# Sums of squares packed through DRAM, and Newton's steps moved as one block in VectorE's order

## What was changed

`sumsq` is stored to DRAM (four blocks of 8 rows) and read back as `packed`, 32 rows x 512 columns laid out over 128 partitions x 128 columns. The guess and Newton's steps run on `packed`, all eight in a row: in steady iterations at place 2 of slot 6, behind the take of h 1, instead of a guess right after ss 2 and seven steps scattered over slots 5 and 6. The inverse norms are stored as 32 rows. In the first phase they come behind the third take of sums, after it the second round at place 4 of slot 0. Unit vectors of the next group's first pair move from place 5 of slot 7 to place 4, ahead of the take of ty. The selectors become sliding windows of smaller constants.

```diff
-    (5, 5): ["newton0"],
-    (6, 0): ["newton1", "newton2"],
-    (6, 1): ["newton3"],
-    (6, 2): ["newton4", "newton5"],
-    (6, 4): ["newton6"],
+    (6, 2): ["norms"],
 }
-UNITS_AT = (0, 0, 0, 0, 0, 0, 0, 5)
+UNITS_AT = (0, 0, 0, 0, 0, 0, 0, 4)
...
+NORM_ROWS = 2 * QKT
+PACKED = NORM_ROWS * TOK // P
...
-    return 32 * (t % 4) + 2 * (t // 4) + e
+    return NORM_ROWS // 4 * (t % 4) + 2 * (t // 4) + e
...
+            def pack_sums(r, parity, last_ss):
+
+                taken(sp, last_ss)
+                rows = NORM_ROWS // 4
+                for c in range(4):
+                    sp.dma_start(sum_rows[parity, c * rows:(c + 1) * rows, :], sumsq[32 * c:32 * c + rows, :])\
+                        .then_inc(sums_out, 16)
+                sp.wait_ge(sums_out, r * 64 + 64)
+                sp.dma_start(packed[:, :], sum_rows[parity].rearrange("r (b q) -> (r b) q", q=PACKED))\
+                    .then_inc(sums_packed, 16)
...
                 load_x(1)
+                pack_sums(0, 0, first_job("ss", 1))
                 norms_to_dram(0, 0)
                 load_norms(0, 0, 0)
                 load_norms(0, 1, 0)
+                pack_sums(1, 1, first_job("ss", 2))
...
                 if prep:
+                    pack_sums(g + 2, b, job_of(g, "ss", SS_ORDER[-1], prep, fin))
                     norms_to_dram(g + 2, b)
...
-            def norm_guess(r, last_ss):
-
-                taken(dve, last_ss)
+            def norm_guess(r):
+
+                dve.wait_ge(sums_packed, r * 16 + 16)
...
-                nc.vector.tensor_scalar(rnorm[:, :].bitcast(i32), sumsq[:, :].bitcast(i32), -0.5, float(RSQRT_MAGIC),
+                nc.vector.tensor_scalar(rnorm[:, :].bitcast(i32), packed[:, :].bitcast(i32), -0.5, float(RSQRT_MAGIC),
...
+            def inverse_norms(r):
+                norm_guess(r)
+                for step in range(NEWTON_STEPS - 1):
+                    norm_newton(r, step)
...
-                if kind == "ss" and i == SS_ORDER[-1]:
-                    norm_guess(group + 1, job)
...
-                    if (kind, i) == ("ss", 1):
-
-                        norm_guess(0, first_job(kind, i))
-                        nc.vector.tensor_copy(turning[:, :], sumsq[:, :]).then_inc(early_sums, 1)
-                        dve.wait_ge(early_sums, 1)
-                        for step in range(NEWTON_STEPS - 1):
-                            norm_newton(0, step)
                     if (kind, i) == ("ss", 3):
                         ln1_stats(1)
+                        inverse_norms(0)
                         unit_vectors(0, 0, 0)
...
-                        step = PLACES * j + place - 1
-                        if isinstance(g, int) and g == 0 and 0 <= step < NEWTON_STEPS - 1:
-                            norm_newton(1, step)
+                        if isinstance(g, int) and g == 0 and (j, place) == (0, 4):
+                            inverse_norms(1)
```

More of the change, by code:

```diff
@@ L164 @@
 RAW_SINGLE = 12
+NORM_ROWS = 2 * QKT
+PACKED = NORM_ROWS * TOK // P
+SUM_SEL, DEN_SEL = 32 + 6, 32 + 7
 def raw_place(t, parity):
@@ L196, in sem @@
             return ctx.enter_context(nc.semaphore(name))
-        consts = sb("consts", [P, P + 4 * 32 + PAIRS * 32 + 2])
+        consts = sb("consts", [P, P + SUM_SEL + DEN_SEL])
         ident = consts[:, 0:P]
-        sum_sel = consts[:, P:P + 128].rearrange("p (i m) -> p i m", i=4)
-        den_sel = consts[:, 2 * P:2 * P + PAIRS * 32].rearrange("p (j m) -> p j m", j=PAIRS)
-        neg_mask = consts[:, 2 * P + PAIRS * 32:2 * P + PAIRS * 32 + 2]
+        sum_sel = [consts[:, P + 6 - 2 * i:P + 38 - 2 * i] for i in range(4)]
+        den_sel = [consts[:, P + SUM_SEL + 7 - j:P + SUM_SEL + 39 - j] for j in range(PAIRS)]
         w_hi = sb("w_hi", [P, 3 * INNER], f16)
@@ L225, in build @@
         sumsq = sb("sumsq", [P, TOK])
-        rnorm = sb("rnorm", [P, TOK])
-        newton = sb("newton", [P, TOK])
+        packed = sb("packed", [P, PACKED])
+        rnorm = sb("rnorm", [P, PACKED])
+        newton = sb("newton", [P, PACKED])
         norms = [sb(f"norms{b}", [P, 2, TOK]) for b in range(2)]
@@ L252, in build @@
         den_ps = ctx.enter_context(nc.psum_tensor("den_ps", [P, 2 * SEQ], f32))
-        norm_rows = nc.dram_tensor("norm_rows", (2, P, TOK), f32, kind="Internal").ap()
+        sum_rows = nc.dram_tensor("sum_rows", (2, NORM_ROWS, TOK), f32, kind="Internal").ap()
+        norm_rows = nc.dram_tensor("norm_rows", (2, NORM_ROWS, TOK), f32, kind="Internal").ap()
         den_rows = nc.dram_tensor("den_rows", (2, 2, PAIRS, 2, SEQ), f32, kind="Internal").ap()
@@ L279, in build @@
         rnorm_steps = sem("rnorm_steps")
+        sums_out = sem("sums_out")
+        sums_packed = sem("sums_packed")
         norms_out = sem("norms_out")
@@ L298, in build @@
         powers_ready = sem("powers_ready")
-        early_sums = sem("early_sums")
         x_high = sem("x_high")
@@ L340, in load_residual @@
                 sp.dma_start(residual[:, :, :].rearrange("p (s t) d -> p s t d", s=2), x_g[g]).then_inc(res_loaded, 16)
+            def pack_sums(r, parity, last_ss):
[7 more added lines that the diff above has]
+                    .then_inc(sums_packed, 16)
             def norms_to_dram(r, parity):
                 sp.wait_ge(rnorm_steps, r * NEWTON_STEPS + NEWTON_STEPS)
-                sp.dma_start(norm_rows[parity], rnorm[:, :]).then_inc(norms_out, 16)
+                sp.dma_start(norm_rows[parity].rearrange("r (b q) -> (r b) q", q=PACKED), rnorm[:, :])\
+                    .then_inc(norms_out, 16)
             def load_norms(g, j, parity):
@@ L356, in load_norms @@
                     row = norm_row(2 * j, e)
-                    rows = norm_rows[0 if isinstance(r, int) and r == 0 else parity, row:row + 33:32, :]
+                    rows = norm_rows[0 if isinstance(r, int) and r == 0 else parity, row:row + NORM_ROWS // 4 + 1:NORM_ROWS // 4, :]
                     sp.dma_start(norms[j % 2][e * DH:(e + 1) * DH, :, :], rows.partition_broadcast(DH))\
@@ L641, in job @@
                     for c in range(4):
-                        mm = nc.tensor.matmul(bank[32 * c:32 * c + 32, :], sum_sel[:, i, :],
+                        mm = nc.tensor.matmul(bank[32 * c:32 * c + 32, :], sum_sel[i],
                                               squares[:, rank(4 * i + c, group) % SQUARES, :],
@@ L705, in denominators @@
                         q = 32 * (2 * e + s)
-                        mm = nc.tensor.matmul(den_ps[q:q + 32, 0:SEQ], den_sel[:, j, :], key_sums[j % 2][:, s, e, :],
+                        mm = nc.tensor.matmul(den_ps[q:q + 32, 0:SEQ], den_sel[j], key_sums[j % 2][:, s, e, :],
                                               start=(j == 0), stop=(j == PAIRS - 1))
@@ L825, in norm_newton @@
                 y, t = rnorm[:, :], newton[:, :]
-                sums = turning[:, :] if isinstance(r, int) and r == 0 else sumsq[:, :]
                 dve.wait_ge(rnorm_steps, r * NEWTON_STEPS + (step + 1))
@@ L834, in norm_newton @@
                 elif step in (1, 4):
-                    op = nc.vector.tensor_tensor(t, t, sums, ALU.mult)
+                    op = nc.vector.tensor_tensor(t, t, packed[:, :], ALU.mult)
                 elif step == 5:
@@ L887, in take @@
                     floor = (NORM_FLOOR * WSCALE) ** 2
+                    if i == 0 and not (isinstance(group, int) and group == 0):
+                        dve.wait_ge(sums_out, group * 64 + 64)
+                    if i == 3 and isinstance(group, int) and group == 0:
+                        dve.wait_ge(sums_out, 64)
                     if i == 0:
@@ L985, in iteration @@
                             elif prep:
-                                norm_newton(g + 2, step)
+                                inverse_norms(g + 2)
             def last():
@@ L1007, in constants @@
     import numpy as np
-    s32 = np.zeros((P, P + 128 + PAIRS * 32 + 2), np.float32)
+    s32 = np.zeros((P, P + SUM_SEL + DEN_SEL), np.float32)
     s32[:, 0:P] = np.eye(P)
[L1011 to L1019, removed]
+    for e in range(2):
+        s32[e * DH:(e + 1) * DH, P:P + SUM_SEL] = (np.arange(SUM_SEL) - 6) % 8 == e
+    s32[:, P + SUM_SEL:] = np.arange(DEN_SEL) % 8 == 7
     return s32
```

## The computation

```python
x = x + attn(layernorm(x))                  # 16 heads of 64
x = x + ffn(layernorm(x))                   # 128 -> 512 -> 128, gelu, binarized weights

# in attn, after its own rmsnorm:
q, k, v = split(x @ Wq), split(k), split(v)
norm = jnp.linalg.norm(x, axis=-1, keepdims=True)          # of q and of k, per head and token
normed = x / jnp.maximum(norm, 1e-12)                      # times (gamma + 1) * 8
sim = jnp.tanh(q @ k.T / 50) * 50 / 8
attn = softmax(sim) @ v @ Wo
```

## The kernel as it stood

| | |
|---|---|
| median of three runs | 1327.76 us (1327.1 to 1328.37) |
| profiled execution: time, span | 1332.06 us, 1330.3 us |
| busy: PE, ACT, DVE, POOL | 89%, 68%, 55%, 36% of the span |
| mean granted TensorE clock | 0.962 of full speed |
| one group, from y's take to the next (L904, 655.62 to 734.19) | 78.57 us |
| VectorE 128x512: L820, L829, L835, L831, L833, L837, L839 (L835 twice a round) | 1055, 739, 836, 755, 1030, 754, 682 ns mean |
| VectorE 128x128: L811, x64; four of them at 696.55 | 372 ns mean; 1.11 us |
| norm_rows<-rnorm, issue to landing | 2.0 us (median) |

### Profiler output for the unedited kernel

One profiled execution on the slowest core, in us unless ns is written; L12 is line 12 of the kernel. 1 busy time (PEld: TensorE's weight loads), 2 busy tenths in 40 slices (PEclk: granted clock), 3 DMA queues, 4 the chain that ended last, 5 costly groups with the idle time before them and its releaser, 6 DMA issues.

```text
span 1330.3 us, 20253 instructions
## 1 busy us (share of the span) xinstructions
PE 1184.8 (89%) x7560; PEld 575.7 (43%) x7560; DVE 733.2 (55%) x1001; ACT 901.4 (68%) x1203; POOL 480.1 (36%) x551
## 2 busy tenths in 40 slices
PE   6889989899998998989899998989999898997765
PEld 1444444444444444444444444444444444444431
DVE  5565565556456556555656654565655556463533
ACT  6777667686776678677677766668786666865340
POOL 0252525343243433424243342524325253333310
PEclk9999999999999999999999999999999999998887
DMA  3416134260523426152351614426161342605220
GB/s 111 112 33 164 52 97 111 56 168 17 152 71 95 113 56 152 33 137 76 83 136 47 161 33 111 97 67 157 30 163 46 101 107 63 153 23 137 72 71 17
DMA packets 78446, 122.43 MB, mean 92 GB/s; under 512 B 7952, under 2 KB 34576, under 8 KB 78352
## 3 DMA queue, kind: packets, MB, share of 16 engines
q1 hardware_dynamic: 77536, 120.36, 35.3%
q10 hardware_dynamic: 816, 0.80, 0.2%
HBM read 111.95 MB, written 9.18 MB: 91 GB/s over the span
## 4 chain that ended last, share of the span: by engine, by line
PE 59%; DVE 22%; DMA 9%; issue 4%; ACT 3%; SPq 1%; POOL 1%; DVEq 0%; ACTq 0%; POOLq 0%
PE score L693 13%; PE work L651 11%; PE work L631 9%; PE work L612 8%; DMA dens<-den_rows 7%; PE work L636 5%; PE work L675 5%; DVE o_sb L873 4%; DVE units L865 4%; PE work L642 3%; PE den_ps L706 3%; DVE newton L835 2%; DVE hid L901 2%; DVE rnorm L820 1%; DVE newton L833 1%
## 5 line engine op out<-in xcount | busy, mean ns | idle before, releaser
L478 POOL TENSOR_TENSOR key_sums<-probs 128x512 f32<-128x512 f32 x256 | 356.4, 1413 | 653.7 <-ACT probs L578 652.6
L573 ACT ACTIVATE probs<-score 128x1024 f32<-128x1024 f32 x256 | 262.6, 1034 | 140.6 <-PE score L693 140.6
L693 PE MATMUL score<-units 64*128 64x256 f32 x2048 | 276.4, 413 | 26.1 <-DVE units L865 26.1
L578 ACT ACTIVATE probs<-probs 128x1024 f32<-128x1024 f32 x256 | 258.8, 1075 | 0.2
L651 PE MATMUL work<-probs,v_sb 128*64 128x256 f32 x2048 | 250.5, 387 | 1.9 <-ACT v_sb L537 1.9
L693 PEld LDWEIGHTS score<-units 64*128 64x128 f32 x2048 | 201.5, 201 | 107.1 <-issue 54.6
L893 DVE COPY o_sb<-work 128x512 f32<-128x512 f32 x128 | 88.3, 690 | 261.7 <-PE work L651 261.7
L524 ACT ACTIVATE squares<-work 128x512 f32<-128x512 f32 x256 | 156.4, 611 | 47.5 <-PE work L631 46.7
L865 DVE TENSOR_TENSOR units<-raw,norms 128x1024 f32<-128x1024 f32 x128 | 181.5, 1419 | 12.0 <-DMA norms<-norm_rows 11.9
L651 PEld LDWEIGHTS work<-probs,v_sb 128*64 128x64 f32 x2048 | 136.2, 137 | 117.1 <-issue 58.2
L537 ACT ACTIVATE v_sb<-work 128x512 f32<-128x512 f32 x128 | 76.2, 613 | 112.2 <-PE work L636 112.1
(11 more groups left out here) (90 smaller groups left out, 1146.1 us busy)
## 6 DMA issues: line engine op xcount, KB each, us to landing
norms<-norm_rows SPq DMA_DIRECT2D x256, 256.0 KB, 5.0
dens<-den_rows SPq DMA_DIRECT2D x128, 256.0 KB, 4.4
norm_rows<-rnorm SPq DMA_DIRECT2D x17, 256.0 KB, 2.0
x_in<-in_tokens_dram SPq DMA_DIRECT2D x16, 256.0 KB, 3.6
residual<-in_tokens_dram SPq DMA_DIRECT2D x16, 256.0 KB, 2.9
out_dram<-out_sb SPq DMA_DIRECT2D x16, 256.0 KB, 2.3
probs<-in_Wkv_dram SPq DMA_DIRECT2D x2, 512.0 KB, 7.1
den_rows<-rden SPq DMA_DIRECT2D x64, 8.0 KB
```

The source lines that it names most:

```text
L478: nc.gpsimd.tensor_tensor(key_sums[b][:, s, :, :], tiles[:, :, 0, :], tiles[:, :, 1, :], ALU.add)\
L573: nc.scalar.activation(probs[j % 2][s][:, :], score[:, s, :], ACT.Tanh, scale=1.0 / SOFTCLAMP).then_inc(scores_taken, 1)
L578: nc.scalar.activation(probs[j % 2][s][:, :], probs[j % 2][s][:, :], ACT.Exp, scale=SOFTCLAMP * DH ** -0.5).then_inc(probs_ready, 1)
L693: mm = nc.tensor.matmul(score[:, s, c:c + SEQ], keys, units[j % 2][own, 0, s * SEQ:(s + 1) * SEQ], start=True, stop=True)
```

## Measured

Change in run time: -0.41%.

The changed kernel takes 1323.75 us (median of 20 runs, 1317.91 to 1332.5), the kernel before 1329.15 us in 20 runs on the same chips. The ratio is 0.9959, 95% interval 0.9945 to 0.9973: about 5 us faster, where 37 were forecast. The profiled execution took 1326.41 us (span 1324.6 us, mean granted clock 0.957, before 0.962).

What follows compares the result with a forecast made beforehand. VectorE's order late in each 78.57 us group was taken as the bound. Savings of 1.6 and about 1.4 us, 3.0 in 14 groups, make 42 us, less some 3 at the start and 2 for shifts: 1291 us, range 1276 to 1310.

Steps and rivals of the forecast that it cites:

- I take 0.33, so 2.6 us for eight: Newton block on VectorE: eight 128-column operations at 0.33 us each, 4.1 us less per round; TensorE gains 1.6 us a group.
- Unit vectors one place earlier: Next group's first scores on TensorE: about 1.4 us more saved, of the 1.5 to 1.6 us that scores wait.
- The round trip of the sums through DRAM: Sums stored and reloaded before Newton: 3.06 us for stores plus 2.0 for the load, 5.1 us, packed sums there about 718.5.
- the feared way to slower: Round trip 10 us instead of 5, VectorE idle, copy 3 us later: 1354 us; chance of slower 0.07.
- The start: Kernel's beginning, round 0 behind the third take and a round trip: some 3 us lost.

## Review

### Why the prediction was right in direction and wrong in size

**The main cause.** The forecast was 1291 us, a gain of 37; measured were 1323.75 us against 1329.15 for the kernel before. Most of the gain was lost because two of the eight packed Newton operations run beside GpSimd's key sums (which add up the attention's weights) and last until those end: 1.34 and 1.24 us instead of 0.29. With nothing changed but that GpSimd's two sums start behind the last Newton step, all eight take 0.23 to 0.29 us and the kernel takes 1285.1 us.

**The step that failed: "I take 0.33, so 2.6 us for eight".** The price was right for VectorE alone (2.5 us with GpSimd's sums out of the way), but the block took 4.5 us in its place. The copy behind it therefore started 9.98 us after the start of the last sums of squares and not the 8.5 forecast. Over 13 steady groups TensorE got 0.21 us a group from it instead of 1.6. The profile before had the sign of it. Operations of one size, 128x512 f32, had means from 682 to 1055 ns there, and GpSimd's pair of sums took 3.31 us beside them instead of 2.50 alone:

```profile
718.39 3.31 POOL L478 TENSOR_TENSOR key_sums<-probs 128x512 f32<-128x512 f32 x2 [2.75 <-ACT probs L578]
```

The 0.37 us that the price was taken from, called an operation "alone", was a mean over 64 operations of 128x128 in sixteen fours. The four of one group took 3.09 us, beside GpSimd's two sums (73.72 to 76.22), where others took 1.11:

```profile
73.21 3.09 DVE L811 TENSOR_SCALAR x_in<-x_in,mom,rms 128x128 f32<-128x128 f32 x4
```

Reading the spread as an average price, not as a neighbour, was the error. The Trainium skill, GPSIMD Engine Reference, section Key points, says that GpSimd shares its SBUF interfaces with VectorE and that it contends with VectorE instructions in a 2-port perf mode or with two SBUF inputs. By that rule the second operation, which has two inputs from SBUF, contends; the trace agrees: 0.29 to 0.33 us in the two rounds without GpSimd's key sums, 1.34 beside them.

**A term that was missing: TensorE's clock.** TensorE had its hidden tiles (the first layer's results, taken by VectorE) sooner, so its waits merged into one of 2.70 us (1.68 before). In the stretch behind it the granted clock was 0.62 of 2.4 GHz in the group shown, with sixteen score matmuls at 3.63 us instead of 2.00. Over 13 groups that stretch, from the copy to the take of y, took 10.96 us in the mean, 10.59 before: 0.37 us a group that the forecast did not count. It varies, with the full clock behind the same wait of 2.70 us in two of the 13 groups. With GpSimd's sums moved the wait is 0.79 us, the granted clock 1.00 and the stretch 9.54 us in all 13. That is 1.42 us a group on top of the 2.02 from the block itself. Less 0.67 given back later it makes 2.77 us in each of 14 groups, 38.8 us; measured were 38.7. So the 1285.1 us come near the forecast of 1291 partly by a term that was not in it.

**Unit vectors one place earlier: right at the scores, wrong for the total.** The scores' wait did fall, from 26.1 us to 8.7. But the output's take now stands behind the unit vectors, so its store starts 0.38 us later after the take of y, and the denominators' stores and loads, ready 1.28 us sooner after it, queue behind the transfers that it opens. The output projection's wait for the last division, which needs those loads, rose from 14.2 to 22.6 us. With the unit vectors put back alone, the kernel took 1330.32 us, so the move is worth 6.6 us, not the 20 that 1.4 us in 14 groups make. With the residual's load, and the wait for the store in front of it, moved behind the denominators', that wait falls to 12.8 us and the kernel takes 1308.14 us. With this and GpSimd's sums moved it takes 1271.01 us, 52.7 us less than the changed kernel. That is more than the 33 us that the forecast missed, because it also brings the clock and an order of transfers that the kernel before never had; how much the new order would have brought there was not run.

**What held.** The round trip of the sums through DRAM took at most 4.87 us where 5.1 was estimated, and VectorE waited only 2.9 us for it in the whole run, so the feared way to slower did not come. The start cost what was forecast: the first sums of the first iteration are taken at 62.73 us instead of 59.06, 3.7 us later, and 3 were allowed.

### What to carry to other kernels

Before moving or shrinking VectorE operations with SBUF inputs, lay GpSimd's timeline beside their new place. Here a 0.29 us operation that met a GpSimd sum lasted until the sum ended, and starting GpSimd's sums 2.5 us later was worth 38.7 us, while the shrinking beside them gave nothing that could be measured. Then look where GpSimd's work lands next: here it met the unit vectors, which took 0.64 us longer. Where the same shape shows different durations in the profile before, look for the neighbour first, and do not take the mean of such a row for a price. When one wait is shortened, follow the chain to the next point where a transfer queue sets the time, and see whether TensorE's remaining wait becomes one longer piece.

### What was not expected of the hardware

Beside GpSimd's 128x512 sums, VectorE's operations of 128x128 do not slow in proportion but last until a GpSimd operation ends: 0.29 us becomes 1.24 to 1.34, four times and more, while operations four times as large in the same place went from 0.69 to 1.03 us. The takes of the hidden tiles, which read PSUM, are not stretched: two of them ran beside GpSimd's sums in the kernel before (718.82 and 720.50 us, 0.81 and 0.80 us long), and all 64 there lie between 798 and 810 ns. TensorE's clock made a shorter wait worth more than itself: from 2.70 us to 0.79 at the wait, and 1.42 us more behind it in the mean.
